# Row maxima made seven slots ahead of the scores instead of eight, in a fused attention and expert block

**Profiler page.** How to read it: one execution, slowest core, us unless ns; L and a number is a source line. 1 busy time by engine, 2 the same in 40 slices (tenths; PEclk the granted TensorE clock), 3 DMA queues, 4 the chain that set the end, 5 groups by cost and what they waited for, 6 DMA issues and landing times.

```text
span 675.0 us, 10640 instructions
## 1 busy us (share of the span) xinstructions
PE 612.6 (91%) x3453; PEld 287.8 (43%) x3453; DVE 506.3 (75%) x1064; ACT 404.8 (60%) x790; POOL 258.3 (38%) x309
## 2 busy tenths in 40 slices
PE   5879999999999999999999999999999739885994
PEld 2332333333333333423333333232378639775863
DVE  5659888989988989888998888987376534333468
ACT  3145777777687777777777777678726224433520
POOL 4221022333362451443435234035245655565610
PEclk9669999999999999999999999999999959998998
DMA  3623132222332224223222123112612223221163
GB/s 102 159 45 98 52 105 75 67 76 71 95 95 64 68 75 126 76 84 86 72 88 75 64 73 89 38 37 86 181 33 57 71 83 89 67 64 55 52 239 136
DMA packets 49612, 56.87 MB, mean 84 GB/s; under 512 B 9833, under 2 KB 38795, under 8 KB 49556
## 3 DMA queue, kind: packets, MB, share of 16 engines
q1 hardware_dynamic: 43928, 46.26, 24.1%
q0 software_dynamic: 4320, 8.47, 3.7%
q10 hardware_dynamic: 1308, 1.46, 0.8%
HBM read 38.36 MB, written 17.92 MB: 83 GB/s over the span
## 4 chain that ended last, share of the span: by engine, by line
PE 67%; DVE 13%; ACT 6%; another core or an unknown queue 5%; DMA 3%; issue 3%; SPq 1%; POOL 1%; ACTq 0%; POOLq 0%; DVEq 0%
PE pv L1584 15%; PE st L1573 15%; PE mx L1558 14%; PE mx L1764 8%; DVE neg_max L1054 6%; PE st L1778 5%; PE misc L1451 3%; PE misc L1478 2%; ACT pt L848 2%; PE misc L1484 2%; PE pv L1752 1%; DVE ln L1011 1%; DMA even_qk<-k_parts 1%; DVE stats_sb L1003 1%
## 5 line engine op out<-in xcount | busy, mean ns | idle before, releaser
L848 ACT ACTIVATE pt<-st 128x512 f32<-128x512 f32 x496 | 282.2, 598 | 106.1 <-PE st L1573 97.1
L1054 DVE TENSOR_REDUCE neg_max<-mx 128x2 f32<-128x1024 f32 x248 | 294.4, 1215 | 50.4 <-PE mx L1558 47.2
L1584 PE MATMUL pv<-pt,vs 128*32 128x512 f32 x1024 | 136.4, 605 | 0.3 <-ACT pt L848 0.3
L733 POOL DMA_INDIRECT routed<-rec,row_u x64 | 64.1, 1002 | 133.9 <-PE pv L1584 115.2
L1573 PE MATMUL st<-even_qk 74*128 74x512 bf16 x256 | 88.6, 387 | 4.9 <-DMA even_qk<-m_rows 2.6
L794 POOL DMA_INDIRECT results<-qs,home_u x71 | 71.1, 1002 | 52.8 <-ACT qs L972 27.8
L1573 PE MATMUL st<-qs,ks 74*128 74x512 bf16 x240 | 81.4, 383 | 1.8 <-ACT pt L848 1.1
L1558 PE MATMUL mx<-even_qk 72*128 72x512 bf16 x240 | 74.3, 391 | 5.5 <-DVE neg_max L1054 3.1
L1558 PE MATMUL mx<-ks,qs 72*128 72x512 bf16 x256 | 76.5, 380 | 2.8 <-DVE neg_max L1054 2.5
L434 POOL TENSOR_TENSOR qk_r<-qk_f,qk_parts 128x512 f32<-128x512 f32 x15 | 17.5, 1164 | 109.6 <-DVE qk_parts L426 109.4
L1344 DVE TENSOR_TENSOR vs<-vs,mx 128x512 f32<-128x512 f32 (+1 forms) x29 | 17.2, 593 | 51.1 <-ACT vs L966 29.2
(11 more groups left out here) (212 smaller groups left out, 781.5 us busy)
## 6 DMA issues: line engine op xcount, KB each, us to landing
even_qk<-q_parts SPq DMA_DIRECT2D x48, 96.0 KB
qs<-q_parts SPq DMA_DIRECT2D x48, 96.0 KB
ks<-k_parts SPq DMA_DIRECT2D x48, 96.0 KB
even_qk<-k_parts SPq DMA_DIRECT2D x42, 96.0 KB
ks<-routed SPq DMA_DIRECT2D x28, 130.0 KB
q_parts<-qk_parts SPq DMA_DIRECT2D x21, 128.0 KB
k_parts<-qk_parts SPq DMA_DIRECT2D x7, 384.0 KB, 2.4
x_in<-L_attn_x SPq DMA_DIRECT2D x8, 256.0 KB
```

Source lines behind the costliest of these rows:

```text
L733: pool.indirect_dma_start(out=routed_dram, out_offset=bass.IndirectOffsetOnAxis(ap=row_u[:, k, t:t + 1], axis=0), in_=rec[b.par][:, k, t, ...
L848: act.activation(pt[n % 2][:, hh, :], score_bank(b, n, hh), ACT.Exp, scale=SCALE).then_inc(exp_done, 1)
L1054: dve.tensor_reduce(neg_max[g % 2][:, hh, 2 * half:2 * half + 2], mx_bank[half][:], AX_X, ALU.max, negate=True).then_inc(mx_free, 1)
L1584: last = pe.matmul(pv_bank[32 * hh:32 * (hh + 1), :], vs[b.par][:, j, HG * g + hh, :], pt[n % 2][:, hh, :], start=(n % Y_SLOTS == 0), stop ...
```

**Timings so far.**

| what | value |
|---|---|
| median of 3 runs | 679.1 us (677.16 to 680.16) |
| profiled execution, own time | 676.78 us |
| its span | 675.0 us |
| TensorE (PE) busy | 612.6 us, 91% of the span |
| VectorE (DVE) busy | 506.3 us, 75% |
| ScalarE (ACT) busy | 404.8 us, 60% |
| GpSimd (POOL) busy | 258.3 us, 38% |
| reductions of the maxima, L1054 | x248, 1215 ns each |
| chain that ended last | PE 67%, DVE 13%, ACT 6% |

**Reference program.**

```python
h = _layernorm(x, axis=-1) * (1 + ca) + sa
q, k, v = (split_heads(_binlinear(h, W, b)) for W, b in ((Wq, bq), (Wk, bk), (Wv, bv)))
att = jnp.einsum('bhtd,bhsd->bhts', q, k) * scale
att = jax.nn.softmax(att, axis=-1)
y = jnp.einsum('bhts,bhsd->bhtd', att, v)
x = x + ga * _binlinear(y.transpose(0, 2, 1, 3).reshape(B, T, C), Wp, bp)
h = _layernorm(x, axis=-1) * (1 + cb) + sb
x = x + gb * ffn(h)      # a shared expert, and 2 of 8 routed experts for each token
```

**Modification.** The fills of a slot belong to the slot seven later. The eleven fills ahead of the first slot stay, so three slots of the first batch make three fills each instead of five, and slot 8 of the last batch makes two fills, where it made none. The wide scores begin at slot 9 of the last batch instead of slot 8. The slots in which the maxima are transposed and split stay as they are.

```diff
-        FIRST_FILLS, CATCH_UP = 11, 5
+        FIRST_FILLS, LEAD = 11, SLOTS // 2 - 1
+        CATCH_UP = 2 * LEAD - FIRST_FILLS
...
         def wide(b, n):

-            return b.const == B - 1 and n >= SLOTS // 2
+            return b.const == B - 1 and n >= SLOTS - LEAD
...
         def fills_at(b, n):
             if b.const == 0 and n < CATCH_UP:
                 f = FIRST_FILLS + 3 * n
                 return [f], [f + 1, f + 2]
-            f = 2 * (SLOTS * b.n + n + SLOTS // 2)
+            f = 2 * (SLOTS * b.n + n + LEAD)
             return ([f], [f + 1]) if f < 2 * SLOTS * B else ([], [])
...
         def scores(b, n, hh):
-                if wide(b, n) and hh == 2 and n == SLOTS // 2:
+                if wide(b, n) and hh == 2 and n == SLOTS - LEAD:
                     pe.wait_ge(mx_free, 2 * HG * G * B)
                 elif wide(b, n):
-                    pe.wait_ge(exp_done, fill - HG + 1 + (n == SLOTS // 2 and hh < 2) * 2)
+                    pe.wait_ge(exp_done, fill - HG + 1 + (n == SLOTS - LEAD and hh < 2) * 2)
```

**Effect.** The edit hardly moved the run time (+0.43%).

| | before | after |
|---|---|---|
| median | 679.54 us (32 runs) | 681.84 us (32 runs) |
| ratio, with its 95% interval | | 1.0043 (1.0022 to 1.0064) |
| profiled execution, own time | 676.78 us | 681.3 us |
| its span | 675.0 us | 679.5 us |
| TensorE / VectorE busy | 612.6 / 506.3 us | 614.0 / 509.2 us |

The kernel became slower by 0.43%, some 2.9 us; the forecast was +0.7 us. The interval leaves out 1, so this can be told from no change. The last row of the table is the stretch of the slots, read from the starts of the 128 groups of product matmuls. It is 2.76 us longer. The start before it also took 1.3 us longer in this one trace (first product at 52.80 us instead of 51.49), in instructions that are the same in both kernels; it did not come back when the changed kernel was run again (the first experiment).

What follows compares the result with a forecast made beforehand. TensorE was taken to set the pace in the steady slots, with VectorE full while the first batch catches up. The terms -1.9 + 0.9 + 1.2 + 0.5 gave +0.7 us, so 679.8 us, range 677.0 to 683.0 us.

Steps and rivals of the forecast that it cites:

- first batch, two fills fewer while VectorE is full: First batch's catch-up: slots 3 and 4 lose one fill each, two reductions of about 1.2 us leave VectorE; 1.9 us off.
- two fills more in slot 8 of the last batch: Last batch: TensorE's 0.86 us wait only moves to slot 9, the two fills' four matmuls are new; 0.9 us added.
- slot 12 of seven batches, transposition behind its own slot's reduction: Slot 12: transposition 0.12 us before its reduction's end, with the signal about 0.17 us, seven times; 1.2 us added.
- slot 5, mostly absorbed: Slot 5: TensorE stops 0.6 us for slot 4's second reduction, mostly absorbed a slot later; 0.5 us added in all.
- slots 1 and 9: Transpositions in slots 1 and 9: no wait expected.
- The strongest way to slower: Slot 5's stop not absorbed, 8 x 0.6 us, and VectorE starved in slot 12, 7 x 0.5 us; about +7 us, 686 us.

Runs made afterwards that it cites:

- the first experiment: The changed kernel run again unaltered, against the kernel before: ratio 1.0032 (0.9997 to 1.0066), slots 432.71 us.
- The kernel with all three uses moved: Changed kernel with next batch's maxima in slot 13, third group's in slot 6, early tables one slot later; against the kernel before: ratio 1.0086, slots 436.69 us.

**Why the kernel became slower, and what the prediction had of it.**

The main cause of the measured 0.43%: with the fills seven slots ahead, the transposition of a group's maxima stands directly behind the reduction that it needs. TensorE stood 6.7 us for reductions at 15 transpositions, where there had been no such wait, and 1.4 us for a bank that the last group's split freed late. The shorter waits of the fills for a free bank (1.3 instead of 5.5 us) did not pay for it: TensorE's waits for VectorE went from 6.4 to 9.4 us, and the slots grew by 2.76 us (2.67 in a second trace). Two runs show that it is this slack. With lead seven in the first batch's slots 3 to 10 only, every later batch took its old time to 0.02 us. With lead seven throughout, but the third group's and the next batch's transpositions one slot later, the shared weights' transpositions out of their way and the tables one slot later, no transposition of maxima waited, and the kernel took 0.9952 (0.9925 to 0.9979) of the time before. That the smaller lead is harmless by itself is not shown by this: the moved transpositions were never tried at lead eight.

Point by point, us ("in the slots" is what the traces show between the first and the last product of the values):

| step of the prediction | forecast | in the slots |
|---|---|---|
| first batch, two fills fewer while VectorE is full | -1.9 | -1.56 |
| two fills more in slot 8 of the last batch | +0.9 | +1.61 |
| slot 12 of seven batches, transposition behind its own slot's reduction | +1.2 | +2.09 |
| slot 5, mostly absorbed | +0.5 | +0.6 |
| sum | +0.7 | +2.7 |

- The direction of all four terms held, the measured 0.43% is within the 0.5% given a chance of 0.79 (its interval reaches 0.64%), and the time, 681.84 us, lay in the range of 677.0 to 683.0. But the sum was 2 us too small, and what was forecast as not to be told from no change can be told from it. The range, 3 us to either side, covered two mis-sized terms, slot 12 and the last batch, and the last batch's term was in part luck: its mechanism was another one.
- First batch: VectorE gave up two reductions of 1.2 us, and 1.56 us arrived. Slot 5 there even grew by 0.12 us, as its transposition now waited 1.03 us for VectorE. With lead seven in the first batch only, the same slots gave 1.57 us.
- Slot 12: the step read one batch, the fourth, had the transposition 0.12 us too early, and with the signal from VectorE to TensorE took 0.17 us for each of seven batches. That leaves 0.05 us for the signal. In the trace after, the transposition began 0.15 us after the reduction's end; 0.12 + 0.15 = 0.27 us is what the slot measured, 0.26 us. In the first batch VectorE ran further behind at that point, TensorE waited 0.46 us for it, and the slot cost 0.53 us; that batch had not been read.
- Slot 5: forecast as a stop of 0.6 us, absorbed by TensorE's wait in the next slot. The stop was 0.57 us in batch 4, and in batches 2 to 6 the next slot gave back all of it (3.84 to 3.38 us). It was not absorbed in batches 7 and 8, whose next slot held no such wait: 0.41 us each. The term's 0.5 us came near the measured 0.6, though this split was not forecast. In slots 1 and 9 no wait was expected, and none came.
- Last batch: the step let TensorE's wait of 0.86 us for the last reduction move to slot 9 and added the matmuls of two fills. The wait did not move, it went, and slots 8 and 9 grew by only 0.36 us. The other 1.25 us came in slot 10, from what the two reductions push back on VectorE. Before, the first table steps ran at 462.75 us in an idle gap and took 0.17 us each. After, they ran at 467.46 us, under GpSimd's 128x512 operations, took 3.2 us together and stood in front of the split that frees TensorE's bank. Moving only the table steps behind the split took 1.58 us out of slot 10.
- The strongest way to slower, named at +7 us, was slot 5 unabsorbed and VectorE starved in slot 12. It came in part: two of eight slot 5s were not absorbed. In slot 12 VectorE's gap did grow, by 0.25 us, but its next reduction waited for a fill's matmuls as before, so this cost nothing more.

The Trainium skill, page "SBUF — State Buffer", section "Who interferes with whom", has the stretched steps as a rule: copies, casts and tensor_scalar in VectorE's two-port modes, and operations with two SBUF inputs, contend with GpSimd for a port pair that one instruction holds for its whole length. The trace agrees: a tensor_scalar that began at 468.25 us ended at 469.39 and a cast that began at 469.43 us ended at 470.62, each as one of GpSimd's two operations of about 1.26 us from 468.07 us ended, while a like step that began between two of them took 0.17 us. The split's steps, which read a PSUM bank, ran after those operations here; in the kernel with the tables one slot later they ran under one of them and took 0.28 us each, no longer than elsewhere.

**What to carry to other kernels.**

How far ahead a producer runs is not only a buffer's depth: it is also the slack of everything that stands in program order behind the last of a set. Here one slot less of it cost 15 waits of TensorE, 6.7 us. Before a lead is cut, go through each later use (transposition, split, bank handed on), in every batch that differs and not only in a steady one, and see which reduction it needs now; then move the use, not only the lead. A use that is moved takes its bank and its engine's time with it: of the three kernels with moved transpositions two were slower than the change alone, by 4.9 and 4.0 us in the slots, where the moved piece met another user of the same bank or the slot in which VectorE chooses the experts, and where TensorE's clock fell for a stretch (next section).

**What the runs showed of the hardware that had not been expected.**

- Small VectorE steps of 0.17 us took 1.14 to 1.20 us while GpSimd ran tensor operations of 128x512, until GpSimd's operation ended. For such a step that is a factor of seven. The kernel before had it too: two table steps of 0.89 and 1.19 us, at 466.26 and 467.18 us, under GpSimd's operations from 465.62 us, with nothing waiting for them.
- In the kernel with only the next batch's maxima moved to slot 13, TensorE's granted clock fell in batch 7. Busy time by window:

```profile
core 0: us, PE busy (x) PEld busy (x) DVE busy (x) ACT busy (x) POOL busy (x), PEclk, DMA share, GB/s
430.00:435.00 5.00, 3.80 (x20) 0.95 (x19) 4.42 (x19) 3.70 (x7) 0.00 (x0) 1.00 0.04 7
435.00:440.00 5.00, 5.00 (x18) 1.36 (x19) 4.00 (x10) 2.16 (x4) 0.00 (x0) 0.63 0.37 116
440.00:445.00 5.00, 4.96 (x27) 1.05 (x29) 3.43 (x8) 2.39 (x5) 0.00 (x0) 0.69 0.00 0
445.00:450.00 5.00, 4.88 (x29) 1.40 (x30) 4.13 (x6) 3.76 (x7) 1.53 (x2) 1.00 0.04 14
```

  The granted clock is the column PEclk, a mean of 5 us. Means of 0.63 and 0.69 are a stretch at half the full clock (1.2 instead of 2.4 GHz) inside the windows. TensorE had just waited 1.16 us for VectorE, in a stretch in which it was busy for 3.80 of 5 us; two slots took 4.93 and 4.24 us instead of 3.25 and 3.18. The kernel with all three uses moved showed the same at the same place (4.99 and 4.18 us), and also in the first batch (0.66 over 98 to 103 us) after a wait of 1.70 us; the other six traces did not. In the batches before, slot 14 was just as long, 4.38 us, but TensorE had more to do in it and waited only 0.5 us; the clock stayed at 1.0. The length of the wait alone does not decide: after single waits of 1.71 us (first batch, the kernel with only the next batch's maxima moved) and 2.03 us (first batch, all three moved) the clock stayed at 1.0 as well. What tips it was not settled.
